# Head 6 of tile 3 is summed by TensorE and masked and kept by ScalarE in place of GpSimd and VectorE, with new orders, banks and fillers

## The diff under test

Head 6 of tile 3 leaves the list of heads that GpSimd sums (`OUTER`) and joins those that TensorE sums and ScalarE keeps (`ALONE`). VectorE's running total of tile 3 starts from head 7 in its place. The places in SBUF for three kept heads are dealt out anew, the heads of tile 3 are summed in another order, and all engines have new lists of calls. Every PSUM bank number is assigned anew (left out below), and the fillers are 22 in place of 23, at other products (the 7 at the very start stay). In the diff the lists follow in the order TensorE, ScalarE, GpSimd, VectorE, each cut to a few lines; in the new ones `turn_y`, `block_k`, `add_bias` and the score work of tiles 0 to 3 stand in another order.

```diff
@@ -48,14 +48,14 @@
 
 
 
-PAIRED = [7, 7, 6, 6]
-OUTER = [[7], [7], [6, 7], [6, 7]]
-ALONE = [[4, 5, 6], [4, 5, 6], [4, 5, 3], [4, 5, 0]]
+PAIRED = [7, 7, 6, 7]
+OUTER = [[7], [7], [6, 7], [7]]
+ALONE = [[4, 5, 6], [4, 5, 6], [4, 5, 3], [4, 5, 0, 6]]
 MORE = [[], [], [], []]
-HOMES = {(3, 7): 'attn', (3, 5): 'kv', (3, 0): 'q', (2, 7): 'x', (2, 5): 'keys', (2, 3): 'wq1', (1, 5): 'wq0'}
+HOMES = {(3, 5): 'attn', (3, 0): 'kv', (3, 6): 'q', (2, 7): 'x', (2, 5): 'keys', (2, 3): 'wq1', (1, 5): 'wq0'}
 DIRECT = [[], [], [], []]
-START = [7, 7, 6, 6]
-SUMMED = [[1, 3, 2, 0], [3, 2, 0, 1], [0, 2, 1], [2, 3, 1]]
+START = [7, 7, 6, 7]
+SUMMED = [[1, 3, 2, 0], [3, 2, 0, 1], [0, 2, 1], [3, 1, 2]]
 GATHERS = [1, 1, 2, 4]
 OUT_ORDER = [0, 2, 1, 3]
 TOTAL = -1
...
-    ('attn', 1): 1, ('attnT', 3): 2, ('hidden', 3, 1): 1, ('kept', 0, 0): 1, ('kv', 0): 1, ('norm', 3): 1,
-    ('pairs', 0, 0): 1, ('pairs', 0, 2): 2, ('pairs', 1, 2): 2, ('pairs', 1, 3): 1, ('pairs', 3, 4): 1, ('q', 0): 1,
-    ('q', 1): 1, ('q', 2): 1, ('y', 0): 4, ('y', 1): 2,
+    ('attnT', 2): 1, ('hidden', 0, 1): 1, ('hidden', 1, 0): 1, ('kv', 1): 3, ('pairs', 0, 1): 2, ('pairs', 0, 3): 1,
+    ('pairs', 1, 4): 2, ('probs', 0, 1): 1, ('probs', 3, 0): 1, ('probs', 3, 1): 1, ('proj', 3): 1, ('q', 0): 1,
+    ('sims', 0): 1, ('y', 0): 2, ('y', 2): 1, ('y', 3): 2,
...
-            warm_up(); project_kv(0); turn_y(0); project_q(0); turn_y(1); score(0); project_kv(1); turn_y(2)
-            project_q(1); project_q(2); turn_scores(0, 0); score(1); turn_scores(0, 1); attend(0, 0); fold_keys(0)
...
-            pair(2, 3); pair(2, 2); pair(2, 0); mix(0, 0); mix(0, 1); turn_sims(3, 1); lower(2, 3); lower(2, 0)
-            lower(2, 2); pair(2, 1); pair(3, 5); pair(3, 4); lower(2, 1); turn_sims(3, 0); lower(3, 5); hidden(3, 1)
-            gather(1, 1, 4); lower(3, 4); gather(1, 0, 4); pair(3, 0); pair(3, 2); mix(1, 1); mix(1, 0); pair(3, 3)
-            lower(3, 2); lower(3, 0); pair(3, 1); lower(3, 3); gather(2, 1, TOTAL); gather(3, 1, 0)
-            gather(2, 0, TOTAL); lower(3, 1); gather(3, 0, 0); gather(3, 1, 7); gather(3, 0, 7); gather(2, 0, 4)
-            gather(2, 1, 4); gather(3, 0, TOTAL); gather(3, 1, TOTAL); mix(2, 0); gather(3, 1, 4); gather(3, 0, 4)
-            mix(2, 1); mix(3, 1); mix(3, 0)
+            warm_up(); project_kv(1); turn_y(0); project_kv(0); project_q(0); turn_y(1); score(0); project_q(1)
+            turn_y(2); turn_y(3); project_q(2); turn_scores(0, 1); score(1); turn_scores(0, 0); attend(0, 1)
...
+            lower(2, 5); hidden(1, 1); lower(2, 4); lower(1, 1); hidden(3, 1); gather(0, 0, 4); pair(2, 0)
+            pair(2, 3); gather(0, 1, 4); turn_sims(3, 1); hidden(2, 1); lower(2, 0); lower(2, 3); pair(3, 6)
+            mix(0, 0); turn_sims(3, 0); pair(2, 2); lower(3, 6); mix(0, 1); pair(3, 0); lower(2, 2); pair(2, 1)
+            gather(1, 0, 4); gather(1, 1, 4); lower(3, 0); pair(3, 5); lower(2, 1); pair(3, 4); mix(1, 0)
+            lower(3, 5); mix(1, 1); pair(3, 3); gather(3, 1, 0); lower(3, 4); gather(2, 0, TOTAL); pair(3, 1)
+            lower(3, 3); gather(3, 1, 6); pair(3, 2); gather(2, 0, 4); lower(3, 1); gather(3, 0, 0); gather(2, 1, 4)
+            lower(3, 2); gather(3, 0, 6); mix(2, 0); gather(2, 1, TOTAL); gather(3, 0, TOTAL); gather(3, 1, TOTAL)
+            gather(3, 0, 4); gather(3, 1, 4); mix(2, 1); mix(3, 0); mix(3, 1)
-            set_up(); copy_y(0); copy_q(0); copy_y(1); copy_y(2); copy_q(1); copy_q(2); exps(0, 0); exps(0, 1)
-            copy_heads(0, 0); copy_scores(1, 1); copy_heads(0, 1); copy_scores(1, 0); copy_fold(); copy_y(3)
...
-            find_below(0, 4); keep(0, 5); copy_norm(2); keep(0, 4); find_below(0, 1); gelu(2, 0); find_below(0, 3)
-            copy_x1(3); copy_simsT(1, 0); copy_high(2); copy_x1(2); copy_sims(2); copy_norm(3); copy_simsT(1, 1)
-            find_below(0, 2); copy_high(3); copy_sims(3); find_below(1, 5); find_below(1, 4); keep(1, 5); keep(1, 4)
-            find_below(0, 0); gelu(3, 0); find_below(1, 3); find_below(1, 6); find_below(1, 2); find_below(1, 0)
-            copy_simsT(2, 1); keep(1, 6); gelu(1, 1); copy_simsT(2, 0); find_below(1, 1); find_below(2, 4)
-            gelu(2, 1); find_below(2, 5); keep(2, 4); keep(2, 5); find_below(2, 3); find_below(2, 2)
-            find_below(2, 0); copy_simsT(3, 1); keep(2, 3); find_below(2, 1); find_below(3, 5); copy_simsT(3, 0)
-            find_below(3, 4); gelu(3, 1); keep(3, 5); keep(3, 4); find_below(3, 2); find_below(3, 0)
-            find_below(3, 3); keep(3, 0); find_below(3, 1)
+            set_up(); copy_y(0); copy_q(0); copy_y(1); copy_y(2); copy_q(1); copy_y(3); copy_q(2); exps(0, 1)
+            exps(0, 0); copy_heads(0, 1); copy_scores(1, 0); copy_scores(1, 1); copy_heads(0, 0); copy_scores(2, 1)
...
+            copy_simsT(0, 1); copy_simsT(0, 0); copy_attn(3); copy_sims(1); copy_attn(2); copy_high(1)
+            find_below(0, 5); find_below(0, 6); keep(0, 5); gelu(1, 0); keep(0, 6); find_below(0, 4); copy_norm(2)
+            gelu(0, 0); copy_simsT(1, 0); keep(0, 4); copy_sims(2); copy_simsT(1, 1); copy_x1(3); copy_high(2)
+            copy_x1(2); gelu(0, 1); find_below(0, 1); find_below(1, 4); copy_norm(3); find_below(0, 3); keep(1, 4)
+            copy_sims(3); copy_simsT(2, 1); copy_high(3); find_below(1, 5); find_below(0, 2); keep(1, 5); gelu(2, 0)
+            find_below(0, 0); find_below(1, 3); gelu(3, 0); find_below(1, 6); find_below(1, 2); keep(1, 6)
+            find_below(1, 0); copy_simsT(2, 0); find_below(2, 5); find_below(2, 4); find_below(1, 1); keep(2, 5)
+            keep(2, 4); gelu(1, 1); gelu(3, 1); find_below(2, 0); find_below(2, 3); copy_simsT(3, 1); gelu(2, 1)
+            keep(2, 3); find_below(3, 6); copy_simsT(3, 0); find_below(2, 2); keep(3, 6); find_below(3, 0)
+            find_below(2, 1); keep(3, 0); find_below(3, 5); find_below(3, 4); keep(3, 5); find_below(3, 3)
+            keep(3, 4); find_below(3, 1); find_below(3, 2)
...
-            merge(0, 2); pair_cands(2, 0); pair_cands(3, 1); resume(1, 7); merge(1, 1); outer(2, 7); outer(2, 6)
-            merge(2, 0); merge(1, 2); pair_cands(3, 0); pair_few(3, 0); merge(2, 1); outer(3, 6); outer(3, 7)
-            merge(2, 2); resume(0, 7); resume(2, 7); merge(3, 0); resume(3, 6); resume(3, 7); resume(2, 6)
...
+            split(2); merge(0, 1); pair_cands(2, 1); resume(0, 7); outer(1, 7); merge(1, 0); pair_few(2, 1)
+            pair_cands(3, 1); merge(0, 2); pair_few(2, 0); merge(1, 1); pair_few(3, 1); pair_cands(2, 0); split(3)
+            outer(2, 6); merge(2, 0); merge(1, 2); pair_few(3, 0); pair_cands(3, 0); merge(2, 1); outer(2, 7)
+            resume(1, 7); outer(3, 7); resume(2, 7); merge(2, 2); resume(3, 7); resume(2, 6); merge(3, 0)
...
-            add_kept(1, 0); find_rest(2, 0); add_kept(1, 1); find_first(3, 1); gate(0, 1); gate(0, 0)
-            find_rest(3, 1); mask(2, 6); finish(0); add_kept(2, 0); add_kept(2, 2); find_first(3, 0); find_rest(3, 0)
-            add_kept(2, 1); gate(1, 1); gate(1, 0); mask(2, 7); mask(3, 6); finish(1); add_kept(3, 2); mask(3, 7)
-            add_kept(3, 3); add_kept(3, 1); gate(2, 0); gate(2, 1); gate(3, 1); gate(3, 0); finish(2); finish(3)
...
+            add_kept(0, 0); find_first(2, 1); add_kept(1, 3); find_rest(2, 1); add_kept(1, 2); add_kept(1, 0)
+            find_first(3, 1); find_first(2, 0); find_rest(2, 0); add_kept(1, 1); find_rest(3, 1); gate(0, 0)
+            gate(0, 1); mask(2, 6); add_kept(2, 0); find_first(3, 0); find_rest(3, 0); finish(0); add_kept(2, 2)
+            gate(1, 0); gate(1, 1); mask(2, 7); add_kept(2, 1); mask(3, 7); finish(1); add_kept(3, 3); gate(2, 0)
+            add_kept(3, 1); add_kept(3, 2); gate(2, 1); gate(3, 0); gate(3, 1); finish(2); finish(3)
```

More of the change, by code:

```diff
@@ L94 @@
 PLACES = {
[L95 to L114, removed]
+    ('attn', 0): 2, ('attn', 1): 1, ('attn', 2): 7, ('attn', 3): 5, ('attnT', 0): 2, ('attnT', 1): 6,
@@ new lines @@
+    ('attnT', 2): 4, ('attnT', 3): 5, ('fold',): 1, ('heads', 0, 0): 0, ('heads', 0, 1): 5, ('heads', 1, 0): 7,
+    ('heads', 1, 1): 7, ('heads', 2, 0): 7, ('heads', 2, 1): 6, ('heads', 3, 0): 5, ('heads', 3, 1): 4,
+    ('hidden', 0, 0): 6, ('hidden', 0, 1): 6, ('hidden', 1, 0): 6, ('hidden', 1, 1): 6, ('hidden', 2, 0): 3,
+    ('hidden', 2, 1): 7, ('hidden', 3, 0): 2, ('hidden', 3, 1): 7, ('kept', 0, 0): 4, ('kept', 0, 1): 5,
+    ('kept', 1, 0): 4, ('kept', 1, 1): 5, ('kept', 2, 0): 0, ('kept', 2, 1): 7, ('kept', 3, 0): 6,
@@ new lines @@
+    ('kept', 3, 1): 1, ('kv', 0): 2, ('kv', 1): 0, ('norm', 0): 2, ('norm', 1): 3, ('norm', 2): 2, ('norm', 3): 3,
+    ('out', 0): 6, ('out', 1): 0, ('out', 2): 0, ('out', 3): 2, ('pairs', 0, 0): 6, ('pairs', 0, 1): 0,
+    ('pairs', 0, 2): 4, ('pairs', 0, 3): 6, ('pairs', 0, 4): 0, ('pairs', 0, 5): 0, ('pairs', 0, 6): 2,
+    ('pairs', 1, 0): 6, ('pairs', 1, 1): 2, ('pairs', 1, 2): 2, ('pairs', 1, 3): 0, ('pairs', 1, 4): 4,
```

(97 more changed lines are left out.)

## The computation

```python
x = x + xattn(layernorm(x), ctx, ctx)
h = layernorm(x); xn = h * rsqrt(mean(h * h) + EPS) * norm_w
q = (xn @ wq).reshape(B, T, 8, 2, 128)
sim = einsum('bthpd,hkpd->pbthk', q, keys)
s1, i1 = top_k(sim[0], 16); s2, i2 = top_k(sim[1], 16)
all_scores = s1[..., :, None] + s2[..., None, :]
final_scores, pk = top_k(all_scores.reshape(..., 256), 16)
hidden = gelu(einsum('btd,bthkd->bthk', xn, expert_down[final_idx])) * relu(final_scores)
out = x + einsum('bthk,bthkd->btd', hidden, expert_up[final_idx])
```

## Where the time went without the edit

| | before |
|---|---|
| time, median of 3 | 90.32 us (90.15 to 90.43) |
| profiled execution's own time | 90.49 us |
| its span on the slowest core | 88.6 us (cores 87.7 to 88.6) |
| busy: TensorE, ScalarE, VectorE, GpSimd | 81.4, 66.9, 70.9, 60.6 us |
| pair matmul of 512 columns, two to a head | 457 ns |
| lowering matmul of 512 columns, two to a head | 383 ns |
| filler matmuls ahead of named products | 23, 7.6 us |
| granted clock of TensorE | full in every slice |

### One profiled run, no edit

One profiled execution on the slowest core, in us unless ns is written; L12 is line 12 of the kernel. 1 busy time (PEld: TensorE's weight loads), 2 busy tenths in 40 slices (PEclk: granted clock), 3 DMA queues, 4 the chain that ended last, 5 costly groups with the idle time before them and its releaser, 6 DMA issues.

```text
span 88.6 us, 1977 instructions; the slowest of 8 cores (87.7 to 88.6 us)
## 1 busy us (share of the span) xinstructions
PE 81.4 (92%) x580; PEld 54.5 (61%) x580; DVE 70.9 (80%) x303; ACT 66.9 (76%) x112; POOL 60.6 (68%) x126
## 2 busy tenths in 40 slices
PE   4969999999999999899988799999999699999990
PEld 1324765755764976535553438765854588589980
DVE  1059993955777999899999999999999889899431
ACT  2324359698899999999999999999989979920000
POOL 2036506988999999999978999999999944300000
PEclk9999999999999999999999999999999999999999
DMA  0989998000000000001903979748399950896011
GB/s 16 267 138 302 324 287 309 24 0 0 7 7 0 4 0 0 0 0 35 200 13 59 178 148 183 142 81 155 59 194 205 190 102 0 163 194 117 7 47 41
DMA packets 3722, 9.30 MB, mean 105 GB/s; under 512 B 384, under 2 KB 1792, under 8 KB 3584
## 3 DMA queue, kind: packets, MB, share of 16 engines
q0 software_dynamic: 1440, 5.24, 31.3%
q1 hardware_dynamic: 1856, 3.61, 14.2%
q10 hardware_dynamic: 416, 0.33, 1.2%
HBM read 3.67 MB, written 0.26 MB: 44 GB/s over the span
## 4 chain that ended last, share of the span: by engine, by line
POOL 38%; PE 27%; DMA 13%; issue 12%; ACT 4%; DVE 3%; POOLq 0%; ACTq 0%
DMA probsT<-scores 9%; PE psum L536 7%; POOL few L776 6%; PE psum L549 6%; POOL cands L795 6%; POOL probsT L830 5%; POOL cands L776 5%; POOL sims_hl L767 4%; DMA x_and_y<-in_x 4%; POOL cands L801 3%; PE psum L517 3%; POOL x_and_y L808 2%; POOL scores L822 2%; PE psum L507 2%; POOL rstd L750 2%
## 5 line engine op out<-in xcount | busy, mean ns | idle before, releaser
L693 ACT ACTIVATE below<-psum,cut 128x1024 bf16<-128x1024 f32 x26 | 28.6, 1148 | 0.8 <-PE psum L507 0.7
L507 PE MATMUL psum<-spread,simsT 128*128 128x512 f32 x52 | 18.6, 457 | 0.4 <-ACT kept L698 0.3
L1028 DVE SCALAR_TENSOR_TENSOR scores<-psum,scores 128x1024 f32<-128x1024 f32 x14 | 17.1, 1220 | 0.8 <-PE psum L517 0.4
L517 PE MATMUL psum<-below,below_ident 128*128 128x512 bf16 x52 | 15.1, 383 | 1.4 <-ACT below L693 1.2
L507 PEld LDWEIGHTS psum<-spread,simsT 128*128 128x128 f32 x52 | 8.9, 190 | 4.4 <-DVE scores L1028 1.1
L822 POOL TENSOR_TENSOR scores<-scores,peak 128x512 f32<-128x512 f32 x6 | 6.2, 1043 | 4.5 <-ACT scores L639 4.5
L497 PEld LDWEIGHTS psum<-xnT,downT 128*128 128x128 f32 x64 | 8.1, 191 | 0.8 <-issue 0.2
L497 PE MATMUL psum<-xnT,downT 128*128 128x128 f32 x64 | 8.6, 277 | 0.0
L808 POOL TENSOR_TENSOR scores<-sims 128x1024 f32<-128x1024 f32 x4 | 8.2, 2043 | 0.0
L517 PEld LDWEIGHTS psum<-below,below_ident 128*128 128x128 bf16 x52 | 3.5, 97 | 7.6 <-ACT below L693 5.5
L549 PE MATMUL psum<-up,geluT 128*128 128x128 f32 x64 | 7.9, 276 | 0.0
(11 more groups left out here) (114 smaller groups left out, 184.9 us busy)
## 6 DMA issues: line engine op xcount, KB each, us to landing
probsT<-kept POOLq DMA_DIRECT2D x3, 512.0 KB, 4.6
wqT<-in_wqT SPq DMA_DIRECT2D x1, 1024.0 KB, 9.4
probsT<-wqT POOLq DMA_DIRECT2D x2, 512.0 KB, 5.5
probsT<-scores POOLq DMA_DIRECT2D x2, 512.0 KB, 6.4
spread_f<-in_spread SPq DMA_DIRECT2D x1, 512.0 KB, 10.6
downT<-in_downT SPq DMA_DIRECT2D x1, 512.0 KB, 11.4
up<-in_up SPq DMA_DIRECT2D x1, 512.0 KB, 12.1
probsT<-keys_and_folded POOLq DMA_DIRECT2D x1, 512.0 KB, 4.9
```

The lines of the kernel that those rows point to most:

```text
L507: mm = pe.matmul(ps[:, s * BANK:(s + 1) * BANK], simsT[:, t, h, :], spread[:, s * BANK:(s + 1) * BANK], start=True, stop=h in DIRECT[t], s ...
L517: mm = pe.matmul(bank(b + s), below_ident[:], below[:, b // 2, s * BANK:(s + 1) * BANK], start=False, stop=True, skip_group_check=True)
L693: nc.scalar.activation(below[:, p.bank // 2, :], p.ps[:], ACT.Relu, scale=-1.0, bias=cut[:, t, h:h + 1]).then_inc(below_ready[p.bank // 2], 1)
L1028: ins = nc.vector.scalar_tensor_tensor(total, p.ps[:], 0.0, total, ALU.max, ALU.add)
```

## Measured

The edit cost 1.7% of the run time.

The changed kernel takes 91.97 us (median of 4 runs, 91.75 to 92.58) against 90.38 us for the kernel before in the same job: a ratio of 1.0172, with a 95% interval of 1.0115 to 1.0228. It is slower by 1.6 us. Now and then an execution has a lower granted clock on the cores of one die and takes some per cent longer; such executions are left out of the ratios, and one of 97.9 us out of the time in experiment 7. In the profiled execution (92.09 us) the span went from 88.6 to 90.2 us, and TensorE's busy time from 81.4 to 83.1 us. TensorE had the full clock in both.

The account below looks back on a forecast made before the run. The prediction took ScalarE to bound the kernel from 30 us on; its 2.2 us of added work, mostly absorbed by gaps, would end it 0.5 to 1.2 us later: 90.32 + 0.5 = 90.8 us, range 89.3 to 92.2.

Parts of the forecast that it names:

- the sum: Whole kernel: 90.32 us before plus 0.5 us for ScalarE ending later, giving 90.8 us; slower had a chance of 0.49.
- ScalarE bounds the kernel, so its 2.2 us more set the loss: From 30 us on: ScalarE is the bound engine and gets a test of 1.15 us and a kept copy of 1.02 us.
- The orders may fill ScalarE's gaps, so it ends 0.5 to 1.2 us later: ScalarE's gaps, 0.5 us between 60 and 70 and about 0.8 to 78.2: if mostly filled, it ends 0.5 to 1.2 us later.
- TensorE gets 1.7 us: TensorE's list: two pair matmuls of 0.46 us and two lowering matmuls of 0.38 us more, 1.7 us by the table.
- Tile 3's transfer leaves later and little of the tail comes back: Tail: only two tests of 1.15 us follow head 4's copy, so the accumulating transfer leaves later and little is recovered.
- The other side: an earlier first test and closed gaps, 89.5 us: Attention stage: ScalarE's first test 1.5 us or more earlier, relieved VectorE and GpSimd close its gaps; near 89.5 us, faster 0.36.

Follow-up runs that it names:

- experiment 7: The kernel before with six more filler matmuls of TensorE in its tail, nothing else changed: 91.81 us, ratio 1.0147, where before took 90.76 us.

## Looking back

### Why the prediction was right on the side and half wrong on the cause

The main cause of the 1.6 us is a longer tail: what TensorE still has to do from its first gather of tile 1 on (a gather is a set of transposes that adds kept heads up in one PSUM bank). That gather starts at nearly the same time in both kernels, 70.43 and 70.61 us on the slowest core, where it waits for an accumulating transfer. From there TensorE works to the end without a gap, 15.9 us before and 17.3 us after: one pair sum (the two matmuls that form a head's sums, 0.47 us) and two lowerings (the two that push what lies below the cut down, 0.44 us each) more are left over at that moment. On all eight cores, also on those that don't wait for the transfer, the tail went from 15.9 to 16.0 us to 17.1 to 17.3 us. The kernel before with six idle matmuls, 1.3 us, put into the same stretch had a tail of 17.2 us and was slower by 1.3 us (ratio 1.0147, interval 1.0049 to 1.0246; by the medians 1.05 us), like the changed kernel (1.0172).

- *Forecast: slower, 90.8 us, in a range of 89.3 to 92.2.* Measured 91.97 us, a ratio of 1.0172 (1.0115 to 1.0228). The side was right and the time inside the range; the loss was 1.6 us where the sum had 0.5, the low end of its own 0.5 to 1.2 us. As the mechanism that gave the sum failed (next point), and slower had a chance of only 0.49, part of this was luck.
- *ScalarE bounds the kernel, so its 2.2 us more set the loss.* This step failed. ScalarE is the busiest engine between 30 and 60 us, and its last test did end 2.3 us later. But with its passes of the new head cut to a sixteenth of their columns the kernel took 92.24 us, and with 2.5 us taken off its passes in the tail 92.26 us: nothing came back in either. With the first, TensorE only waited longer for the transfer, 0.3 to 0.9 us on all eight cores. A busy share of ten tenths showed the densest engine, not what the end waits for: the chain of waits of the kernel before goes from the first gather to the last product through TensorE alone, on every core.
- *The orders may fill ScalarE's gaps, so it ends 0.5 to 1.2 us later.* Missed: it ended 2.28 us later. Its first threshold test started at 30.75 us, not at 29.60, and the two passes came on top.
- *TensorE gets 1.7 us.* The durations of the rows overlap; at the pace at which TensorE starts them the four matmuls are 0.9 us (0.47 + 0.44). TensorE was as busy up to 70 us in both kernels, 65.5 us each, and had done one pair and two lowerings of the other heads less for it: 0.9 us went to the new head's own pair and lowering, which lie ahead of the gather; what the other 0.4 us went to was not traced.
- *Tile 3's transfer leaves later and little of the tail comes back.* Right, and underrated. It was issued at 78.9 us, not 75.0, and landed at 84.1 us, just when its gather was due. With TensorE relieved of 1.2 us in the tail, ScalarE of 2.5 us and the transfer of tile 2 out, the kernel still took 92.03 us, and the tail was 16.9 us, held by this transfer. With TensorE's relief alone (92.4 us) the transfer of tile 2 held the tail at the same 16.9 us. So of the 1.4 us by which the tail grew on the slowest core, 0.4 us is TensorE's list alone; the other 1.0 us is held by the list and by two late transfers, each of them enough.
- *The other side: an earlier first test and closed gaps, 89.5 us.* Neither came: the first test was 1.15 us later, and GpSimd, freed of 2.0 us, spent 3.7 us waiting for ScalarE's kept copy ahead of that transfer.

Two things stay open. The first is how much the head alone and the new orders alone contribute. Putting the head back in the new orders (96.5 us) and moving it alone in the old ones (97.1 us) both opened holes of their own, of up to 2.5 us on TensorE, and say nothing on it. The second is what lies ahead of the gather. On a core that doesn't wait for the transfer (core 0), TensorE's work follows on an addition of VectorE and runs from there to the end with no gap over 0.1 us: from 60.2 to 85.5 us before and from 61.5 to 87.1 us after. What made the second one start 1.3 us later was not traced. Nor was it tried whether a shorter TensorE list and earlier transfers of tiles 2 and 3 together give the time back.

### What to carry to other kernels

Find the last point at which several engines and transfers meet and that all later work stands behind, and add up what each in-order list still holds behind it. Here work saved ahead of that point on one engine gave nothing back (ratios 1.0198 and 1.0148 against 1.0172), as another arrived there no earlier, and 1.3 us of work added behind it cost about its length. Look at all cores, not only the slowest: a wait that heads the chain on one may be absent on the others. Price a matmul by the step between starts in the chain of waits, not by its own duration. In a tuned kernel several chains end within some tenths of a us, so relieving one engine and seeing no gain doesn't acquit it; adding work to it in the faster kernel tells more.

### What the runs showed of the hardware

The granted clock followed TensorE's holes, and not on every core. With the head moved alone in the old orders, the slowest core shows (a row per us: busy time of each engine, granted clock in the third column from the right):

```profile
core 5: us, PE busy (x) PEld busy (x) DVE busy (x) ACT busy (x) POOL busy (x), PEclk, DMA share, GB/s
...
79.00:80.00 1.00, 0.26 (x2) 0.11 (x2) 0.69 (x1) 1.00 (x2) 0.00 (x0) 1.00 1.07 205
80.00:81.00 1.00, 0.34 (x2) 0.00 (x0) 0.62 (x1) 0.69 (x1) 0.00 (x0) 1.00 0.72 135
81.00:82.00 1.00, 0.34 (x2) 0.34 (x3) 0.61 (x1) 0.00 (x0) 0.00 (x0) 0.85 0.00 0
82.00:83.00 1.00, 1.00 (x7) 1.00 (x6) 0.00 (x0) 0.00 (x0) 0.00 (x0) 0.50 0.00 0
83.00:84.00 1.00, 1.00 (x6) 1.00 (x6) 0.00 (x0) 0.00 (x0) 0.00 (x0) 0.50 0.00 0
```

TensorE was busy for 0.94 of the 3 us from 79 to 82 us, and the clock fell to 0.50, which is 1.2 GHz, just as it had full work again. Core 1 of the same execution had similar holes (0.60, 0.00 and 0.82 us busy in those three) and kept the full clock. The two cores that fell have spans of 94.8 and 95.1 us, the other six 92.9 to 93.5 us. The Trainium skill, "TensorE: Matmul & The Clock Gate", section "What's actually happening", states that the clock has two levels, 1.2 and 2.4 GHz; the rows agree, with 0.50 and 1.00 and a mixed value where the level changed within the stretch.

Accumulating transfers of 512 KB took quite different times to land within one execution: with TensorE relieved in the tail, 8.26 us for the one issued at 62.9 us and 4.59 us for the one issued at 75.0 us. In the changed kernel the one issued at 62.3 us took 8.15 us. What made the earlier ones longer was not traced.
